# Row of the maximum into the query ring: by four small DMAs instead of TensorE and ScalarE

### What is the reference?

```python
def layer(x):                     # x: [1024, 128], ctx: [6404, 128]
    qh = heads(norm(x) @ Wq.T + bq)             # [16, 1024, 8]
    kh, vh = heads(ctx @ Wk.T + bk), heads(ctx @ Wv.T + bv)   # [16, 6404, 8]
    attn = softmax(einsum('htd,hsd->hts', qh, kh) * 8 ** -0.5)  # second layer: masked
    x = x + tanh(g_xattn) * (merge(einsum('hts,hsd->htd', attn, vh)) @ Wo.T + bo)
    return x + tanh(g_ffn) * top2_of_8_experts(norm(x))
# twice; GELU experts in the first layer, gated SiLU experts in the second
```

### What does the change do?

- The matmuls that turn the maximum, their copy by ScalarE and their place in the order of the score banks are taken out.
- GpSimd cuts the maximum into two parts instead of three; VectorE transposes them in 32-by-32 squares, after two more groups of items; four small DMAs (one for each square, 8 rows of 32 elements) move them into `q_ring`.
- The items run 15 ahead instead of 12, and the burst with a fourth item is the third of a unit instead of the ninth.
- SyncE issues the four DMAs between the second and third group of key loads; for the first unit of a layer, SyncE issues two of them, ahead of the next head's keys in the first layer, and ScalarE two.
- The loads of the experts' weights are issued after the third and the fifth unit instead of ahead of the loop.

```diff
@@ -70,13 +70,14 @@
 NPAIR = HALF // P
 NM = KCH * NPAIR
 MW = 494
-AHEAD = 12
+AHEAD = 15
 BURST = 3
 NB = NT // BURST
 VH = 2 * H
-FULL_BURST = 8
-ROWS_AT = 16
-MPARTS = 3
+FULL_BURST = 2
+ROWS_GROUP = 2
+TURN_AFTER = 2
+SQUARE = 32
 FREE_AT = (NM - AHEAD) // BURST
 K_GROUPS = [(0, 3), (3, 6), (6, 9), (9, KCH)]
 UPPER = 6
@@ -129,13 +130,10 @@
 
 def score_bursts(n):
 
-    steps = [[("score", n, BURST * b + i) for i in range(BURST)] for b in range(NB)]
-    if n + 1 < VH:
-        steps[ROWS_AT - 1].append(("rows", n + 1, 0))
-    return steps
-
-
-SCORES = [("rows", 0, 0)] + [u for n in range(VH) for step in score_bursts(n) for u in step]
+    return [[("score", n, BURST * b + i) for i in range(BURST)] for b in range(NB)]
+
+
+SCORES = [u for n in range(VH) for step in score_bursts(n) for u in step]
 SCORE_AT = {u: n for n, u in enumerate(SCORES)}
 
 
@@ -209,9 +207,8 @@
         o_raw = sb("o_raw", [P, QGW])
         m_part = sb("m_part", [P, 2, NM])
         m_neg = sb("m_neg", [P, 2, NPAIR])
-        m_left = sb("m_left", [P, 2, NPAIR])
-        m_cut = sb("m_cut", [P, NPAIR, MPARTS], BF16)
-        ident_b = sb("ident_b", [P, P], BF16)
+        m_hl = sb("m_hl", [P, 2, SQUARE], F32R)
+        m_rows = sb("m_rows", [P, 2, SQUARE])
         w_att = sb("w_att", [P, 2, 4, C])
         b_col = sb("b_col", [P, 2, 2])
         b_row = sb("b_row", [P, 2, C])
@@ -257,7 +254,7 @@
         NCH = -(-TK // HALF)
         chunk_w = [min(HALF, TK - HALF * c) for c in range(NCH)]
         CTX_CHUNKS = [(0, 2 * HALF), (2 * HALF, 6 * HALF), (6 * HALF, TK)]
-        ROW_IN, SMALL_IN = 2 * 16, 16 * 11
+        ROW_IN, SMALL_IN, MAX_IN = 2 * 16, 16 * 11, (P // SQUARE) * 16
         K_IN, Q_IN, OUT_IN = 4 * 16, 4 * 16, (QG + 2) * 16
         Q_BANK = 0, 4
 
@@ -307,6 +304,13 @@
             if l:
                 count += sum(2 if m < 2 else 1 for m in range(slot, n + 1, QRING))
             return sem(f"q_in_{slot}"), Q_IN * count
+
+        def move_maximum(eng, n, b):
+
+            off = n % QRING * HALF
+            rows = q_ring[KR + 1:KR + 1 + PARTS, off:off + HALF].rearrange("a (p x) -> a p x", p=NPAIR)
+            eng.dma_start(rows[:, :, SQUARE * b:SQUARE * b + SQUARE].bitcast(F32),
+                          m_rows[SQUARE * b:SQUARE * b + PARTS * NPAIR, n % 2, :]).then_inc(sem("rows_in"), 16)
 
         block = ctx.enter_context(nc.Block())
 
@@ -329,9 +333,6 @@
                 for n, w in enumerate(("gamma", "beta")):
                     sp.dma_start(gb_col[:, n:n + 1], a[w].rearrange("(c o) -> c o", o=1)).then_inc(sem("small_in"), 16)
                 sp.dma_start(br_row[:, :], a["br"].partition_broadcast(P)).then_inc(sem("small_in"), 16)
-                sp.dma_start(w1_0, a["w1_0"].rearrange("e d f -> d e f")).then_inc(sem("experts_in0"), 16)
-                sp.dma_start(w2_0.rearrange("p e t d -> p (e t) d"),
-                             a["w2_0"].rearrange("e (t f) d -> f (e t) d", f=P)).then_inc(sem("experts_in0"), 16)
 
             def store_k(l, c0=0, c1=NCH):
                 for c in range(c0, c1):
@@ -416,7 +417,7 @@
 
                 store_q(0)
                 store_k(0)
-                sp.wait_ge(sem("ring_set"), RING_SET)
+                first_maximum(0)
                 sp.wait_ge(sem("q_stored0"), 16 * 2)
                 load_queries(0, 2)
                 sp.wait_ge(sem("copied_over"), REPEAT_AT["q1"] + 1)
@@ -444,17 +445,40 @@
                 for what in range(QG + 2) if n < VH - 1 else range(3):
                     move_rows(sp, n, what)
 
+            def load_experts(l, n):
+
+                if n == 2:
+                    if l:
+                        sp.wait_ge(sem("v_proj1"), NCH)
+                        sp.wait_ge(sem("k_proj1"), NCH)
+                    sp.dma_start((w1_0, w1_1)[l], a[f"w1_{l}"].rearrange("e d f -> d e f")).then_inc(sem(f"experts_in{l}"), 16)
+                if n == 4:
+                    sp.dma_start((w2_0, w2_1)[l].rearrange("p e t d -> p (e t) d"),
+                                 a[f"w2_{l}"].rearrange("e (t f) d -> f (e t) d", f=P)).then_inc(sem(f"experts_in{l}"), 16)
+
+            def first_maximum(l):
+
+                sp.wait_ge(sem("m_turned"), l * VH + 1)
+                move_maximum(sp, 0, 0)
+                move_maximum(sp, 0, 1)
+
             def load_heads(l):
 
                 for n in range(VH - 1):
-                    if n % 2 and n // 2 + KRING < H:
-                        for g, (_, c1) in enumerate(K_GROUPS):
+                    keys_left = n % 2 and n // 2 + KRING < H
+                    for g, (_, c1) in enumerate(K_GROUPS):
+                        if g == ROWS_GROUP:
+                            sp.wait_ge(sem("m_turned"), l * VH + n + 2)
+                            for b in range(P // SQUARE):
+                                move_maximum(sp, n + 1, b)
+                        if keys_left:
                             sp.wait_ge(sem(f"scored{l}"), SCORE_AT["score", n, min(4 * c1, NT) - 1] + 1)
                             load_keys(l, n // 2 + KRING, g)
                     if n + QRING < VH:
                         sp.wait_ge(sem(f"scored{l}"), SCORE_AT["score", n, NT - 1] + 1)
                         load_queries(l, n + QRING)
                     move_out(l, n)
+                    load_experts(l, n)
                     if l == 0 and n % 2 and n // 2 <= NFULL // MCH:
                         check_mask(n // 2)
 
@@ -469,11 +493,7 @@
             move_out(0, VH - 1)
             load_first1()
             build_mask()
-            sp.wait_ge(sem("v_proj1"), NCH)
-            sp.wait_ge(sem("k_proj1"), NCH)
-            sp.dma_start(w1_1, a["w1_1"].rearrange("e d f -> d e f")).then_inc(sem("experts_in1"), 16)
-            sp.dma_start(w2_1.rearrange("p e t d -> p (e t) d"),
-                         a["w2_1"].rearrange("e (t f) d -> f (e t) d", f=P)).then_inc(sem("experts_in1"), 16)
+            first_maximum(1)
             load_heads(1)
             move_out(1, VH - 1)
             for half in range(2):
@@ -544,8 +564,8 @@
                     link(nc.gpsimd.tensor_scalar(pick_h[32 * g:32 * g + H, :].rearrange("p (h d) -> p h d", d=HD), of, 1.0, 0.0, ALU.mult, ALU.add))
                 for e in range(E):
                     link(nc.gpsimd.memset(rank[:, e:e + 1], float(E - e)))
-                link(nc.gpsimd.tensor_tensor(pick_e[:, :], ident_f[0:2 * E, 0:E], ident_f[0:2 * E, E:2 * E], ALU.add))
-                nc.gpsimd.tensor_scalar(ident_b[:, :], ident_f[:, :], 1.0, 0.0, ALU.mult, ALU.add).then_inc(sem("constants"), 1)
+                link(nc.gpsimd.memset(m_hl[:, :, :].bitcast(F32), 0.0))
+                nc.gpsimd.tensor_tensor(pick_e[:, :], ident_f[0:2 * E, 0:E], ident_f[0:2 * E, E:2 * E], ALU.add).then_inc(sem("constants"), 1)
                 pool.wait_ge(sem("constants"), 1)
 
             def low_keys(c):
@@ -579,15 +599,12 @@
             def cut_maxima(l, n):
 
                 pool.wait_ge(sem("m_whole"), l * VH + n + 1)
-                if n:
-                    pool.wait_ge(sem(f"scored{l}"), SCORE_AT["rows", n - 1, 0] + 1)
-                of, left = m_neg[:, n % 2, :], m_left[:, :, :]
-                link(nc.gpsimd.tensor_scalar(m_cut[:, :, 0], of, 1.0, 0.0, ALU.mult, ALU.add))
-                link(nc.gpsimd.tensor_tensor(left[:, 0, :], of, m_cut[:, :, 0], ALU.subtract))
-                link(nc.gpsimd.tensor_scalar(m_cut[:, :, 1], left[:, 0, :], 1.0, 0.0, ALU.mult, ALU.add))
-                link(nc.gpsimd.tensor_tensor(left[:, 1, :], left[:, 0, :], m_cut[:, :, 1], ALU.subtract))
-                nc.gpsimd.tensor_scalar(m_cut[:, :, 2], left[:, 1, :], 1.0, 0.0, ALU.mult, ALU.add).then_inc(sem("m_parts"), 1)
-                pool.wait_ge(sem("m_parts"), l * VH + n + 1)
+                if l * VH + n > 1:
+                    pool.wait_ge(sem("m_turned"), l * VH + n - 1)
+                of, high, low = m_neg[:, n % 2, :], m_hl[:, n % 2, 0:NPAIR], m_hl[:, n % 2, NPAIR:2 * NPAIR]
+                link(nc.gpsimd.tensor_scalar(high, of, 1.0, 0.0, ALU.mult, ALU.add))
+                nc.gpsimd.tensor_tensor(low, of, high.bitcast(F32), ALU.subtract).then_inc(sem("m_low"), 1)
+                pool.wait_ge(sem("m_low"), l * VH + n + 1)
 
             def add_out_bias(l):
 
@@ -630,9 +647,6 @@
                     add_mask((n - 3) // 2)
                 if n == 3 + 2 * (NFULL // MCH):
                     fold_mask()
-            pool.wait_ge(sem("scored0"), SCORE_AT["score", VH - 1, NT - 1] + 1)
-            nc.gpsimd.memset(q_ring[KR:KR + 32, 0:2 * HALF].bitcast(F32), 0.0).then_inc(sem("row_cleared"), 1)
-            pool.wait_ge(sem("row_cleared"), 1)
             add_residual()
             add_out_bias(1)
             for n in range(VH):
@@ -700,14 +714,6 @@
                     act.wait_ge(sem("o_moved"), OUT_IN * (l * VH + n))
                 A(o_raw[:, :], ps[:, 7, 0:QGW], ACT.Identity).then_inc(sem(f"o_raw{l}"), 1)
 
-            def set_rows(l, unit):
-
-                _, n, _ = unit
```

(47 more changed lines are left out.)

### What did one profiled run look like?

How to read it: one execution, slowest core, us unless ns; L and a number is a source line. 1 busy time by engine, 2 the same in 40 slices (tenths; PEclk the granted TensorE clock), 3 DMA queues, 4 the chain that set the end, 5 groups by cost and what they waited for, 6 DMA issues and landing times.

```text
span 2412.5 us, 80766 instructions
## 1 busy us (share of the span) xinstructions
PE 2354.7 (98%) x34118; PEld 1452.3 (60%) x34118; DVE 2079.9 (86%) x3171; ACT 1890.8 (78%) x3594; POOL 150.2 (6%) x409
## 2 busy tenths in 40 slices
PE   9999999999999999988989999999999999999989
PEld 4666666666666666644445666666666666666543
DVE  5899999999999999934347999999999999999354
ACT  5688888888888888953323888988888888888822
POOL 4200000000000000001000000000000000000000
PEclk9899999999999999988986999999999999999989
DMA  5311111111110000031001000000000000000000
GB/s 196 110 45 45 45 46 46 45 45 45 45 45 35 35 35 34 6 112 51 5 25 54 35 35 35 35 35 35 35 34 34 34 34 34 34 33 11 3 1 9
DMA packets 43046, 99.52 MB, mean 41 GB/s; under 512 B 7061, under 2 KB 19641, under 8 KB 42425
## 3 DMA queue, kind: packets, MB, share of 16 engines
q1 hardware_dynamic: 41192, 93.97, 10.8%
q10 hardware_dynamic: 1488, 0.34, 0.1%
HBM read 77.11 MB, written 15.74 MB: 38 GB/s over the span
## 4 chain that ended last, share of the span: by engine, by line
DVE 58%; PE 38%; ACT 2%; issue 1%; DMA 1%; SPq 0%; ACTq 0%; DVEq 0%
DVE m_part L901 56%; PE ps L1214 11%; PE ps L1224 9%; PE ps L1349 5%; PE ps L1357 4%; PE ps L1184 4%; PE ps L1138 1%; ACT probs L718 1%; PE ps L1107 1%; ACT q_ring L708 1%; DVE m_neg L909 1%; PE ps L1369 1%; PE ps L1237 0%; PE ps L1126 0%; PE ps L1169 0%
## 5 line engine op out<-in xcount | busy, mean ns | idle before, releaser
L901 DVE TENSOR_REDUCE m_part<-ps 128x1 f32<-128x494 f32 (+1 forms) x2774 | 1916.6, 767 | 80.7 <-PE ps L1214 80.5
L718 ACT ACTIVATE probs<-ps 128x512 f32<-128x512 f32 (+1 forms) x3264 | 1715.5, 597 | 233.3 <-PE ps L1184 193.2
L1184 PE MATMUL ps<-q_ring,k_ring 35*128 35x512 f32 x3264 | 1143.6, 447 | 3.0 <-ACT probs L718 0.4
L1214 PE MATMUL ps<-k_ring,q_ring 33*128 33x494 f32 x3328 | 1116.2, 441 | 6.7 <-DVE m_part L901 2.6
L1224 PE MATMUL ps<-probs,v_all 128*9 128x128 f32 x26112 | 919.8, 274 | 0.0
L1224 PEld LDWEIGHTS ps<-probs,v_all 128*9 128x9 f32 x26112 | 605.4, 90 | 311.0 <-issue 252.0
L1214 PEld LDWEIGHTS ps<-k_ring,q_ring 33*128 33x128 f32 x3328 | 532.6, 187 | 378.4 <-issue 205.1
L1184 PEld LDWEIGHTS ps<-q_ring,k_ring 35*128 35x128 f32 x3264 | 547.2, 184 | 49.6 <-ACT q_ring L708 26.4
L585 POOL TENSOR_SCALAR m_cut<-m_neg 128x4 bf16<-128x4 f32 x64 | 12.8, 200 | 1832.2 <-DVE m_neg L909 1779.5
L771 ACT ACTIVATE probs<-ps,b_col 128x512 f32<-128x512 f32 x32 | 20.2, 683 | 66.9 <-PE ps L1349 66.9
L1021 DVE TENSOR_TENSOR probs<-big,ps 128x512 f32<-128x512 f32 x40 | 25.0, 683 | 43.2 <-ACT probs L759 25.0
(11 more groups left out here) (147 smaller groups left out, 682.3 us busy)
## 6 DMA issues: line engine op xcount, KB each, us to landing
k_ring<-k_parts SPq DMA_DIRECT2D x372, 96.0 KB
k_ring<-k_parts SPq DMA_DIRECT2D x124, 112.2 KB
q_ring<-q_parts SPq DMA_DIRECT2D x240, 32.0 KB
big<-in_mask_t SPq DMA_DIRECT2D x10, 640.0 KB, 7.9
k_parts<-k_ring SPq DMA_DIRECT2D x12, 512.0 KB, 3.1
k_parts<-big SPq DMA_DIRECT2D x12, 512.0 KB, 4.1
o_t<-o_raw SPq DMA_DIRECT2D x254, 4.0 KB
big<-in_w SPq DMA_DIRECT2D x1, 2048.0 KB, 8.8
```

Source lines behind the costliest of these rows:

```text
L718: A(kept(n, t)[0:k, :], ps[0:k, e_bank(unit), :], ACT.Exp, scale=SCALE).then_inc(sem(f"exp_done{l}"), 1)
L901: V.tensor_reduce(m_part[:, n % 2, j:j + m], ps[:, i % MB:i % MB + m, 0:MW], AX.X, ALU.max).then_inc(sem(f"mx_done{l}"), 1)
L1184: pe.matmul(bank, k_ring[0:ROWS_EXP, koff:koff + P], q_ring[0:ROWS_EXP, qoff:qoff + HALF], start=not masked, stop=True).then_inc(sem(f"sco ...
L1214: pe.matmul(bank, q_ring[row:row + ROWS_MAX, qoff:qoff + P], k_ring[row:row + ROWS_MAX, koff:koff + MW], start=not masked, stop=True).then ...
```

### How fast was the old version?

| what | value |
|---|---|
| time, median of 3 runs | 2413.63 us (2410.85 to 2434.13) |
| profiled execution, its own time | 2414.66 us |
| profiled execution, span | 2412.5 us |
| PE busy | 2354.7 us (98%) |
| DVE busy | 2079.9 us (86%) |
| ACT busy | 1890.8 us (78%) |
| chain that ended last | DVE 58%, PE 38%, ACT 2% |
| of it the maxima, DVE m_part L901 | 56% |
| mean granted TensorE clock | 0.972 |

### Faster or slower?

Run time went up by 20.5%.

The changed kernel took 2911.86 us, the median of four executions (2908.48 to 3013.85), against 2414.96 us before (also the median of four): a ratio of 1.2046 with a 95% interval of 1.1993 to 1.2098. The prediction was 2400 us with a range of 2384 to 2424, so it missed by some 512 us.

The account below looks back on a forecast made before the run. VectorE's maxima were taken to set the attention loop's pace. A net 0.24 us over 62 steady units saved 15 us and the tails cost 3: 2413.6 - 15 + 3, about 2402, leaned to 2400 us, range 2384 to 2424.

Parts of the forecast that it names:

- the row's copy by ScalarE makes a gap in VectorE's work: Attention loop: the maximum row's copy takes ScalarE 0.59 us and a score bank; VectorE idles 0.57 us a unit; 0.5 returned.
- VectorE pays 0.26 us a unit for the transpose and for one pair of banks fewer: Work added to VectorE in each attention unit: about 0.2 us for transposing 32 columns, 0.06 us for one pair fewer.
- The counts: Bursts' starts among the four score banks: 8 pairs a unit instead of 9, two singles replacing one pair.
- the longer lead-in costs 3 us at the ends of both layers: Three more lead-in items leave one more tail burst at ScalarE's 1.54 us, 3 us in both layers.
- the experts' weights land long before use: Experts' loads, moved into the attention loop, were claimed to land long before use; no time was added for them.
- the strongest way to the other side: Attention loop: a row stalling the queue 1 us in each unit, about 2463 us; slower by over 1% given 0.13.
- only 2.9 us left for the landing: Row by DMA: of five bursts' 8.8 us, some 3.5 us go to VectorE's lag, groups and transpose, 2.4 to DMA issues.

### Why was the prediction wrong?

**The main cause.** One late row of maxima, moved by DMA, stopped TensorE's matmuls for 2.8 us in the first layer, at 265.0 to 267.8 us (its weight loads for 3.1 us); the clock fell from 2.4 to 1.2 GHz and did not return for 1,273 us, to the end of that layer's attention loop. A unit (one head, 512 queries) took 51.0 us at the lower clock and 30.1 us at the higher, and 1,273 us hold 25 units: 25 x 20.9 = 523 us lost. With the 2.8 us of the pause, and less the 0.54 us by which each of about 37 other units was shorter, that makes some 506 us; 497 were measured. A pause by hand of 1.5 us of the weight loads, put into the kernel before with nothing of the change, gave 2929.39 us; 3.1 us gave 2938.81 (one execution each). The changed kernel with the experts' weights loaded ahead of the first layer's loop, and the small loads of weights and constants at its end, took 2391.68 us, ratio 0.99.

**Step: the row's copy by ScalarE makes a gap in VectorE's work, and taking it away gives back about 0.5 us a unit.** Right in mechanism, and somewhat small: where the clock was full, VectorE was busy 599.31 of 600 us, and a unit took 30.09 us against 30.64 us before the change.

**Step: VectorE pays 0.26 us a unit for the transpose and for one pair of banks fewer.** Mis-sized. The counts were right (8.0 pairs and 36 singles a unit, against 9.0 and 34). But VectorE's time for a unit was 30.1 us before, without its gap, and 30.1 us after. The transpose takes 0.20 us, of which 0.13 us pass before the next reduction begins (258.33 to 258.46 us), and the whole added cost drowned in the rest; the traces don't say where it was made good. So the steady gain was 0.54 us a unit, not 0.24. This error ran the other way and was small.

**Step: the longer lead-in costs 3 us at the ends of both layers.** Somewhat small. In the changed kernel with the experts' weights loaded ahead of the loop, the first units of the two layers were 2.6 us longer than before and what follows the last maxima 3.0 us longer, 5.6 us in all. The 60 units between gave back 32.6 us, and the first layer's loop began 9.6 us later, of which only 0.5 us show in the changed kernel itself; that leaves the 17.5 us by which this kernel's span was shorter.

**Step: the experts' weights land long before use.** True, and the wrong question; this is the first step that failed. I asked when the load is needed and not what stands behind it. The second load (2 MB) was issued at 241.2 us, just ahead of eight DMAs of keys; the load took all DMA engines until about 250.5 us, the keys then moved on about two of sixteen, and the row, issued at 258.6 to 261.2 us, released TensorE only at 267.7 us. The same loads at the same places in the kernel that turns its row on TensorE took 2412.13 us, ratio 1.0 (0.9988 to 1.0012): in these places they hurt only together with a score that waits for a DMA. The change joined the two.

**Step: the strongest way to the other side is a row that is late in each unit, at its own length, about 2463 us.** I had counted only 2.9 us left for the landing, which was the right worry. But I took a wait to cost its own length; this is the second step that failed, and the one that made the size of the miss. One late row cost some 180 times its length, by the clock. The profile before could have warned of it: between the first and the last unit of either layer it had no pause of TensorE's weight loads above 0.45 us and a clock of 1.00, so nothing in it showed that this loop stands a longer one.

**Why the clock stayed low.** At 1.2 GHz a burst of three items, three score tiles and their value products takes 2.98 us, and in each TensorE's weight loads wait, for a bank from VectorE and for a tile from ScalarE, 0.65 us in one place alone. 48 groups of filler matmuls that wait for nothing, given to the changed kernel in the eleventh unit, lifted the clock within their 7.1 us, and it held: 2484.29 us instead of 2911.86. So the lower clock was not imposed for a fixed time: the loop by itself did not come back from it, and unbroken matmuls brought it back. What in the loop keeps it down, the waits or the kind of its matmuls, was not told apart, as the filler differs in both. The Trainium skill, "TensorE: Matmul & The Clock Gate", section "What's actually happening", says that a clock gate is set by how busy the array has been recently. The filler agrees with that. The loop shows that the profile's busy row can't be read as this: it has TensorE busy 400.00 of 400 us at a clock of 0.50.

**What stays open.** Moving the second load by one unit (2891.07 us) or both loads to late units without key loads (2490.1 us) only moved the fall: in the profiled executions of the two it came three times, each time behind a pause of 1.4 to 1.7 us behind a load that held all DMA engines, and twice of these the pause lay in the middle of matmuls that wait for nothing. Late instructions are the likely reason and were not tested. In the loop a packet of instructions comes about every 7.5 us. Ahead of these three pauses it came 13.8, 12.8 and 12.8 us after the one before it, and ahead of the pause of 0.9 us that passed without a fall 11.5 us; where the same loads did no harm in the first layer (both loads of the changed kernel, and the second in the kernel that turns its row on TensorE) the gaps were 7.2, 9.2 and 11.2 us. That would say why the same load stops TensorE in some units and not in others, but no run varied it alone.

### What carries over to other kernels?

Before a value that TensorE waits for is moved by DMA, list every transfer that the same queue issues ahead of it in that unit, with its time on the DMA engines, and not only the traffic in an ordinary unit; large loads belong where nothing small and urgent stands behind them. Read the granted clock along the span before anything else when a loop of many small matmuls gets slower: here a single pause turned into a loss over a hundred times its length. Such a loop wants either proof that TensorE never stands still for long, or a few unbroken matmuls now and then that bring the clock back.

### What did the runs show of the hardware?

- In this loop a pause of TensorE's weight loads of 1.4 to 1.7 us brought the clock from 2.4 to 1.2 GHz (in the kernel before, 1.48 us by hand; in three changed kernels 1.41, 1.49, 1.62 and 1.74 us). One pause of 0.94 us, five of 0.76 us in the last unit of the first layer before the change, and the waits of 0.43 us in each unit did not.
- The clock stayed at 1.2 GHz for 1,273 us with TensorE shown as busy the whole time, and rose within 7.1 us of matmuls that waited for nothing.
- The key loads, eight DMAs of 96 KB, moved at about 50 GB/s on two of sixteen DMA engines (share 0.13), where the experts' load reached 299 GB/s on all of them; the row, four DMAs of 1 KB issued behind them, took 6.5 us from its last issue.
- TensorE stopped for 1.6 and 1.7 us inside a group of matmuls without a wait, twice, right behind loads that held the DMA engines (102.8% of sixteen engines' time over 9.5 us), 1 to 2 us after a packet of instructions that came 12.8 to 13.8 us after the one before it, where 7.5 us are usual.
